# A bias as a one-row product in TensorE, a gather straight into its place, and another order of SyncE's reads

### What does this kernel compute?

```python
def _L0_txt_ref(idx, emb):
    p = _rosa(idx)                       # a predicted token for each place, or -1
    out = emb[jnp.clip(p, 0)]
    return jnp.where((p == -1)[..., None], 0.0, out)

def _L0_attn_ref(x, ...):                # selective scan over the tokens
    ...
    dA = jnp.exp(dt_t[..., None] * A)
    dBx = (dt_t * x_t)[..., None] * B_t[:, None, :]
    h = dA * h + dBx
    y = jnp.einsum('bdn,bn->bd', h, C_t)
    ...

def _L0_ffn_ref(x, ...):
    h = new_gelu(jnp.einsum('bte,he->bth', x, W0) + b0)
    out = jnp.einsum('bth,eh->bte', h, W1) + b1
    return out

h = jnp.concatenate([_L0_tok_ref(x, ...), _L0_txt_ref(x_txt, L0_txt_emb)], axis=1)
h = h + _L0_attn_ref(_layernorm(h), ...)
h = h + _L0_ffn_ref(_layernorm(h), ...)
```

### Which lines change?

Three things change. SyncE issues the same reads in another order: the first chunk of dt is read back before u is written, and the chunks of u and dt alternate. The bias b1 is no longer added by GpSimd; each of the three token tiles of the last projection begins its accumulation with a product of a row of ones (1 x 128) and the bias (1 x 192). The gather of the text embedding goes straight into `h` at j = 3, behind a memset of that place; buffer, copy and their semaphore are gone, and VectorE's statistics wait for the gather.

```diff
@@ -167,7 +167,7 @@
         obuf = sb("obuf", [P, 2, 3, C])
         txt_row = sb("txt_row", [P, 1], I32)
         txt_tok = sb("txt_tok", [P, 1], I32)
-        txt_emb = sb("txt_emb", [P, C])
+        ones_row = sb("ones_row", [1, P])
         stats = sb("stats", [P, 3, 3, 6])
         mv = sb("mv", [P, 3, 3, 2])
         veps = sb("veps", [P, 3, 3])
@@ -207,7 +207,7 @@
         row_ready = sem("row_ready")
         tok_in = sem("tok_in")
         emb_in = sem("emb_in")
-        txt_copied = sem("txt_copied")
+        txt_cleared = sem("txt_cleared")
         h_posted = sem("h_posted")
         x_posted = sem("x_posted")
         stat_done = [sem(f"stat_done{i}") for i in range(3)]
@@ -242,7 +242,6 @@
         o_drained = sem("o_drained")
         g_filled = sem("g_filled")
         g_drained = sem("g_drained")
-        h2b_done = sem("h2b_done")
         y_read = sem("y_read")
         scaled = sem("scaled")
         h2_done = sem("h2_done")
@@ -426,21 +425,26 @@
                     wait_sp(dt_done, a.count(1, 1))
                     for k in range(KD):
                         sp.dma_start(blocks(dt_d, k, 1), dt[:, k, 1:NTOK]).then_inc(dt_saved[k], 16)
+
+                    wait_sp(dt_saved[0], a.count(16, 16))
+                    wait_sp(dA_done, b.count(UNITS, QUADS))
+                    sp.dma_start(dt_rep[:, 0, :], all_states(dt_d, 0)).then_inc(dt_in[0], 16)
                     for chunk in range(CHUNKS):
                         wait_sp(u_in[chunk], b.count(16, 16))
                     wait_sp(u_done, a.count(1, 1))
                     for k in range(KD):
                         sp.dma_start(blocks(u_d, k, 0), u[:, k, :]).then_inc(u_saved[k], 16)
-                    for chunk in range(2):
-
-                        wait_sp(dt_saved[chunk], a.count(16, 16))
-                        wait_sp(dA_done, b.count(UNITS, QUADS * (chunk + 1)))
-                        sp.dma_start(dt_rep[:, chunk, :], all_states(dt_d, chunk)).then_inc(dt_in[chunk], 16)
+                    wait_sp(u_saved[0], a.count(16, 16))
+                    wait_sp(dBx_done, b.count(UNITS, QUADS))
+                    sp.dma_start(u_rep[:, 0, :], all_states(u_d, 0)).then_inc(u_in[0], 16)
+
+                    wait_sp(dt_saved[1], a.count(16, 16))
+                    wait_sp(dA_done, b.count(UNITS, QUADS * 2))
+                    sp.dma_start(dt_rep[:, 1, :], all_states(dt_d, 1)).then_inc(dt_in[1], 16)
+                    wait_sp(u_saved[1], a.count(16, 16))
+                    wait_sp(dBx_done, b.count(UNITS, QUADS * 2))
+                    sp.dma_start(u_rep[:, 1, :], all_states(u_d, 1)).then_inc(u_in[1], 16)
                     wait_sp(dt_saved[2], a.count(16, 16))
-                    for chunk in range(2):
-                        wait_sp(u_saved[chunk], a.count(16, 16))
-                        wait_sp(dBx_done, b.count(UNITS, QUADS * (chunk + 1)))
-                        sp.dma_start(u_rep[:, chunk, :], all_states(u_d, chunk)).then_inc(u_in[chunk], 16)
                     wait_sp(u_saved[2], a.count(16, 16))
                     wait_sp(dBx_done, b.count(UNITS, QUADS * 3))
                     sp.dma_start(u_rep[:, 2, :], all_states(u_d, 2)).then_inc(u_in[2], 16)
@@ -505,6 +509,7 @@
                                          base=EMBED_CHOICES[1] - CH - 1, pattern=[[0, 1]], channel_multiplier=-1))
             link(nc.gpsimd.memset(minus_half[:], -0.5))
             link(nc.gpsimd.memset(pos[:], 0.0))
+            link(nc.gpsimd.memset(ones_row[:], 1.0))
             assert prep[0] == POOL_CONST
 
             pool.wait_ge(pos_in, 16)
@@ -552,20 +557,14 @@
                     elif s.ahead:
                         drive(a, n - UNITS)
                     if j == 0 and s.front:
-                        wait_alone(pool, txt_copied, f.count(1, 0))
+                        wait_alone(pool, emb_in, f.count(16, 0))
                         nc.gpsimd.tensor_copy(txt_row[:], row_table[:, bass.ds(f.index(), 1)]).then_inc(row_ready, 1)
                         nc.gpsimd.memset(txt_tok[:], NO_ROW).then_inc(row_ready, 1)
-                        nc.gpsimd.memset(txt_emb[:], 0.0).then_inc(row_ready, 1)
-                        wait_alone(pool, row_ready, f.count(3, 3))
+                        wait_alone(pool, row_ready, f.count(2, 2))
 
                         pool.indirect_dma_start(txt_tok[:], None, txt_d.rearrange("b (t o) -> (b t) o", o=1),
                                                 bass.IndirectOffsetOnAxis(ap=txt_row[:, 0:1], axis=0),
                                                 bounds_check=NB * NTXT - 1, oob_is_err=False).then_inc(tok_in, 16)
-                    if j == 1 and s.front:
-                        wait_alone(pool, tok_in, f.count(16, 16))
-                        pool.indirect_dma_start(txt_emb[:], None, emb_d,
-                                                bass.IndirectOffsetOnAxis(ap=txt_tok[:, 0:1], axis=0),
-                                                bounds_check=V - 1, oob_is_err=False).then_inc(emb_in, 16)
                     if j == 3 and s.behind:
                         norm(c, 1)
                     if j == 3 and s.scan:
@@ -576,16 +575,21 @@
                         nc.gpsimd.tensor_tensor(h_post[:, b.par], h[:, b.par], beta[:, None, :].broadcast_to([P, 3, C]),
                                                 ALU.add).then_inc(h_posted, 1)
                         nc.gpsimd.tensor_copy(x_post[:], xn[:, b.par]).then_inc(x_posted, 1)
+                    if j == 3 and s.front:
+
+                        wait_alone(pool, h_posted, b.count(1, 1))
+                        nc.gpsimd.memset(h[:, f.par, 2, :], 0.0).then_inc(txt_cleared, 1)
+                        wait_alone(pool, tok_in, f.count(16, 16))
+                        wait_alone(pool, txt_cleared, f.count(1, 1))
+                        pool.indirect_dma_start(h[:, f.par, 2, :], None, emb_d,
+                                                bass.IndirectOffsetOnAxis(ap=txt_tok[:, 0:1], axis=0),
+                                                bounds_check=V - 1, oob_is_err=False).then_inc(emb_in, 16)
                     if j == 4 and s.behind:
                         wait_alone(pool, mixed_done, c.count(3, 3))
                         nc.gpsimd.tensor_tensor(xn2[:], xn2[:], gamma[:, None, :].broadcast_to([P, 3, C]), ALU.mult)\
                             .then_inc(scaled, 1)
                         wait_alone(pool, scaled, c.count(1, 1))
                         nc.gpsimd.tensor_tensor(res[:], xn2[:], h_post[:, c.par], ALU.add).then_inc(h2_done, 1)
-                    if j == 5 and s.front:
-                        wait_alone(pool, emb_in, f.count(16, 16))
-                        wait_alone(pool, h_posted, b.count(1, 1))
-                        nc.gpsimd.tensor_copy(h[:, f.par, 2, :], txt_emb[:]).then_inc(txt_copied, 1)
                     if j == 5 and s.ahead:
 
                         wait_alone(pool, sp_act, a.count(4, 3))
@@ -606,10 +610,6 @@
                             wait_alone(pool, u_saved[k], a.count(16, 0))
                         wait_alone(pool, dt_done, a.count(1, 1))
                         nc.gpsimd.tensor_tensor(u[:], xz[:, a.par, 0:KD], dt[:], ALU.mult).then_inc(u_done, 1)
-                    if j == 9 and s.behind:
-                        wait_alone(pool, xn2_done, c.count(3, 3))
-                        nc.gpsimd.tensor_tensor(res[:], res[:], b1[:, None, :].broadcast_to([P, 3, C]), ALU.add)\
-                            .then_inc(h2b_done, 1)
 
             run(pool, step)
 
@@ -821,12 +821,15 @@
                                                        ident[0:n, 0:n])
                         last.then_inc(full, 1)
 
-                def to_tokens(tiles, bank, x, weights, n):
+                def to_tokens(tiles, bank, x, weights, n, bias=None):
                     for i, t in enumerate(tiles):
                         t0 = TOK[t][0]
+                        y = bank[:, i * C:(i + 1) * C]
+                        if bias is not None:
+                            nc.tensor.matmul(y, ones_row[:], bias[0:1, :], start=True, stop=False)
                         for k in range(n):
-                            last = nc.tensor.matmul(bank[:, i * C:(i + 1) * C], x[:, k, t0:t0 + P], weights[:, k, :],
-                                                    start=(k == 0), stop=(k == n - 1))
+                            last = nc.tensor.matmul(y, x[:, k, t0:t0 + P], weights[:, k, :],
+                                                    start=(bias is None and k == 0), stop=(k == n - 1))
                     return last
 
                 for j in range(UNITS):
@@ -893,10 +896,10 @@
                         pe.wait_ge(gelu_done, c.count(1, 1))
                         if s.scan:
                             pe.wait_ge(y_read, s.batch.count(KD, 2))
-                        to_tokens((0, 1), free_bank(s.batch), gT, w1, KH).then_inc(g_filled, 1)
```

(8 more changed lines are left out.)

### What did one profiled run look like?

How to read it: one execution, slowest core, us unless ns; L and a number is a source line. 1 busy time by engine, 2 the same in 40 slices (tenths; PEclk the granted TensorE clock), 3 DMA queues, 4 the chain that set the end, 5 groups by cost and what they waited for, 6 DMA issues and landing times.

```text
span 4305.9 us, 67840 instructions
## 1 busy us (share of the span) xinstructions
PE 3717.3 (86%) x18213; PEld 2275.7 (53%) x18213; DVE 3847.1 (89%) x3768; ACT 3340.6 (78%) x6023; POOL 3744.3 (87%) x2786
## 2 busy tenths in 40 slices
PE   2788888889889889889889889889888888888886
PEld 2355555555555555555555555555555555555554
DVE  6899989999999999989989989989989999999986
ACT  2587888787787787787788788888887787787784
POOL 3789899889889889889889889889888898898884
PEclk8699999898898898888988988988989999988988
DMA  2332332332332332332332332332333333323320
GB/s 69 124 120 90 127 119 90 125 119 90 126 119 89 127 119 88 128 118 88 128 116 90 128 111 95 128 107 100 128 106 100 128 100 106 128 95 111 123 99 16
DMA packets 187986, 464.60 MB, mean 108 GB/s; under 512 B 23702, under 2 KB 97237, under 8 KB 187953
## 3 DMA queue, kind: packets, MB, share of 16 engines
q1 hardware_dynamic: 182352, 463.54, 32.2%
q0 software_dynamic: 5600, 0.67, 0.2%
HBM read 388.14 MB, written 82.18 MB: 109 GB/s over the span
## 4 chain that ended last, share of the span: by engine, by line
PE 33%; DVE 22%; issue 17%; ACT 14%; POOL 9%; DMA 4%; DVEq 1%; POOLq 0%; ACTq 0%; SPq 0%
PE work L806 15%; DVE states L1018 14%; PE y_ps L788 8%; ACT states L638 6%; POOL big L539 5%; PE work L866 4%; DVE big L1028 3%; DMA big<-u_blocks 2%; PE y_ps L787 2%; ACT xn L645 2%; DMA u_blocks<-u 2%; ACT L745 1%; PE y_ps L828 1%; PE work L820 1%; DVE stats L1008 1%
## 5 line engine op out<-in xcount | busy, mean ns | idle before, releaser
L539 POOL TENSOR_TENSOR big<-big,bcr 128x972 f32<-128x972 f32 x1024 | 2296.8, 2261 | 274.5 <-DMA big<-u_blocks 212.5
L1018 DVE TENSOR_TENSOR_SCAN states<-states,big 128x972 f32<-128x972 f32 x1024 | 2235.2, 2183 | 248.6 <-ACT states L638 183.8
L638 ACT ACTIVATE states<-big,A 128x324 f32<-128x324 f32 x3072 | 1463.7, 524 | 245.7 <-DVE big L1028 236.2
L1028 DVE TENSOR_TENSOR big<-states,bcr 128x972 f32<-128x972 f32 x1024 | 1193.1, 1165 | 80.5
L788 PE MATMUL y_ps<-big,fold 128*32 128x324 f32 x6144 | 919.4, 473 | 206.4 <-DVE big L1028 205.0
L806 PE MATMUL work<-xT,w_in 96*128 96x324 f32 x1536 | 636.5, 564 | 173.3 <-ACT xz L654 171.4
L806 PEld LDWEIGHTS work<-xT,w_in 96*128 96x128 f32 x1536 | 341.6, 237 | 455.9 <-ACT xz L654 207.7
L788 PEld LDWEIGHTS y_ps<-big,fold 128*32 128x32 f32 x6144 | 182.5, 110 | 661.9 <-DVE big L1028 342.2
L806 PE MATMUL work<-x2T,w 96*128 96x324 f32 x1536 | 471.3, 451 | 7.5 <-ACT gT L663 6.8
L806 PEld LDWEIGHTS work<-x2T,w 96*128 96x128 f32 x1536 | 277.7, 190 | 203.5 <-issue 92.6
L828 PEld LDWEIGHTS y_ps<-w,gT 128*128 128x128 f32 x1536 | 361.2, 256 | 23.3 <-issue 8.3
(11 more groups left out here) (131 smaller groups left out, 4600.8 us busy)
## 6 DMA issues: line engine op xcount, KB each, us to landing
big<-dt_blocks SPq DMA_DIRECT2D x256, 486.0 KB, 8.6
big<-u_blocks SPq DMA_DIRECT2D x256, 486.0 KB, 6.9
bcr<-bc_rows SPq DMA_DIRECT2D x128, 648.0 KB, 4.3
img<-img_dram SPq DMA_DIRECT2D x64, 588.0 KB, 3.8
u_blocks<-u SPq DMA_DIRECT2D x192, 162.0 KB
dt_blocks<-dt SPq DMA_DIRECT2D x192, 161.5 KB
out_dram<-obuf SPq DMA_DIRECT2D x64, 147.0 KB
out_dram<-obuf SPq DMA_DIRECT2D x64, 96.0 KB
```

Of the source, the lines that this page charges most:

```text
L539: nc.gpsimd.tensor_tensor(rows3(dBx[:, r, :]), rows3(u_rep[:, chunk, :]), bcr[:, b.par, 0, q, None, :].broadcast_to([P, ROWS, NTOK]), ALU. ...
L638: last = nc.scalar.activation(states[:, buf, t], dt_rep[:, chunk, t], ACT.Exp, scale=A[:, e, q:q + 1])
L1018: nc.vector.tensor_tensor_scan(states[:, buf, 0:UNIT], states[:, buf, 0:UNIT], dBx[:, j % DRIVES, :], 0.0, ALU.mult, ALU.add).then_inc(sca ...
L1028: nc.vector.tensor_tensor(rows3(prod[:, r, :]), rows3(states[:, buf, 0:UNIT]), bcr[:, b.par, 1, q, None, :].broadcast_to([P, ROWS, NTOK]), ...
```

### What were the times without the change?

| | before |
|---|---|
| median of 3 runs | 4308.43 us (4300.08 to 4311.48) |
| profiled execution, its own time | 4307.64 us |
| its span in the profile | 4305.9 us |
| mean granted clock of TensorE | 0.895 |
| PE busy | 3717.3 us (86%) |
| VectorE (DVE) busy | 3847.1 us (89%) |
| ScalarE (ACT) busy | 3340.6 us (78%) |
| GpSimd (POOL) busy | 3744.3 us (87%) |
| chain that ended last | PE 33%, DVE 22%, issue 17%, ACT 14%, POOL 9%, DMA 4% |

### What was expected?

No single engine was taken to bound the roughly 65 us batch: VectorE's scans, then waits through TensorE and ScalarE, with GpSimd at the batch turn. The sum was 4308 - 30 + 6 = 4284 us, range 4235 to 4322.

### What happened to the run time?

New time over old: 1.0526, so slower.

The changed kernel takes 4526.37 us (median of 4 runs, 4521.79 to 4528.88) against 4306.04 us for the kernel before (4 runs): a ratio of 1.0526, 95% interval 1.0501 to 1.0550, some 220 us more. It is slower by 3.4 us in each of the 64 batches.

What follows compares the result with a forecast made beforehand.

Steps and rivals of the forecast that it cites:

- the products cost 1.2 us a batch and stand where TensorE has slack, a charge of 6 us: Last projection on TensorE: three one-row products at 414 ns, 1.2 us a batch, mostly in slack; charged 0.1 us a batch.
- The strongest way to the other side: Added products delay ScalarE's first activations 0.6 us a batch, GpSimd's relief is idle: about 4340 us; slower by over 0.3%: 0.17.
- GpSimd's relief and the earlier read of u would give 30 us: GpSimd loses about 1.75 us a batch; VectorE's wait for it, 49 us in 64 batches, shrinks: some 30 us credited.
- GpSimd's wait for that read was to shrink by 2 to 3 us a batch: At the batch turn, reading u ahead of one dt read should cut GpSimd's 3.1 us wait by 2 to 3 us.
- the middle of a batch runs at half clock and that no single engine bounds it: After VectorE's scans, waits go through TensorE and ScalarE, partly at half clock: eight projections took 4.62 us; no engine bounds.

### Why was the prediction wrong?

The main cause of the measured outcome: the one-row bias product, put first in each tile of the last projection, kept TensorE at 1.2 GHz there for longer, and VectorE waited for the sums 3.7 us a batch (143.0 us in 39 batches). Over the 64 batches of each trace the first two of the three tiles took 9.56 us in the mean, 8.76 us of it at half clock; in the kernel before they took 5.71 us, 3.34 us of it at half clock. 64 times VectorE's wait is 235 us; the kernel became 220 us slower. With the bias back on GpSimd and all else of the change kept it took 4300.63 us. With the same product over 128 rows instead of one it took 4313.71 us, 13 us above the kernel before on its chip, and not 220.

**That the products cost 1.2 us a batch and stand where TensorE has slack, a charge of 6 us: wrong, the step that failed.** It failed by the price first. The 0.9 us that VectorE had waited for these sums in 41 batches said that the slack was enough before, not how large it was; but it was there. In one batch of the kernel before the third tile's sums were ready about 1 us before VectorE took them (TensorE's last product of it ended at 2198.09, VectorE began to read at 2199.26). That would have hidden the 1.2 us of the forecast nearly whole. Products over 128 rows at the same place did cost about that (the first two tiles grew by 0.7 us, 6.40 against 5.71, and the third tile's product took 0.6 us), and with them VectorE waited 2.9 us for these sums in 41 batches. The one-row products made the first two tiles alone longer by 3.9 us a batch (9.56 against 5.71), and that the slack could not hide.

**The price was mis-sized in two ways.** Each product is two instructions (128 products on `y_ps` stand as x256), and in the first two tiles these took 587 ns each, not 414. The larger part was not priced at all: the 24 old instructions beside them went from 414 to 510 ns, 2.1 us a batch by the busy times ((500.3 - 365.6) / 64). That mean of 414 ns, well above the 335 ns of the third tile under full clock, showed ahead of the run that part of the stage went by at half clock, where twelve instructions took 4.1 us in the changed kernel against 2.2 us at the full one. The question to ask was what brings the clock back here, and whether the new instruction does its part in that. It was not asked.

The Trainium skill, "TensorE: Matmul & The Clock Gate", section "Part 1: The HAM clock gate", says that the throttled state is the default and "activity releases the throttle". By that rule a stage that keeps TensorE busy gets its clock back. The trace agrees that there are two levels here, 0.50 and 1.00, and that with full-height products alone the higher one was back within 4 us; but with one-row products among them PE was busy for the whole of 2.00 us in every 2 us row, and the clock stayed at 0.50. Being busy, as the profile counts it, was not enough to release it here.

**The strongest way to the other side, that the added products push ScalarE's first activations of the next batch by 0.6 us a batch while GpSimd's relief is idle time: the direction came, by another path and too small.** It was priced at about 4340 us (0.6 us in each of 64 batches gives 4346). VectorE was hit first and directly, through the output sums. ScalarE's wait for TensorE's logits also rose, from 113.0 us in 41 batches to 142.3 us in 39, 0.9 us a batch. But it was as large with the 128-row products (144.0 us in 41 batches, against 104.5 with the bias back on GpSimd), and that kernel was only 13 us slower than the one before. So this path is not where the 220 us came from; whether it makes those 13 us was not tried. That GpSimd's relief is idle time came true, as the next step shows.

**That GpSimd's relief and the earlier read of u would give 30 us: wrong.** GpSimd did lose 89 us of work. With the gather and the order of reads alone, VectorE's wait for GpSimd fell from 31.6 to 15.7 us in 41 batches, the direction that was forecast, but its wait for ScalarE rose from 133.3 to 151.0 us, and the ratio was 0.9988 (0.9964 to 1.0012). The reading that fits is that a wait for one engine had covered a wait for another that ended just behind it; it is argued from these sums. With the bias taken off GpSimd too and put into 128-row products, the two waits were 18.8 and 146.7 us, again the same sum, and GpSimd spent its free time waiting for the read of u: 147.6 us in 41 batches instead of 92.2. GpSimd's wait for that read was to shrink by 2 to 3 us a batch; by the gather and the order alone it went from 127.2 to 92.2 us in 41 batches, 0.85 us each, and the read itself from 6.9 to 5.3 us (median, issue to landing). Why by no more was not followed up. How the small effects of the gather and of the order divide was not tried.

**That the middle of a batch runs at half clock and that no single engine bounds it: right.** Eight projections took 4.62 us there before, at a granted clock of 0.50 from 2603 to 2607.9 us, and 4.63 us in the changed kernel.

### What carries over to other kernels?

A product added to a stage that starts at half clock is not priced by its own duration. Read the granted clock around the stage first; if it falls there, do not put a one-row product first. Spread the bias over all 128 rows (a matrix of 1/128 against the bias in every partition: 13 us here instead of 220), or put the product behind the full-height ones (23 us here, one run). Neither was faster than the kernel before: what GpSimd gained by losing the addition it spent waiting for a read. And if one engine's waits for two others are close in time, take off what is left of the second before crediting the first: 15.9 us less for GpSimd became 17.7 us more for ScalarE.

### What did the runs show of the hardware?

- One active row and 128 active rows took the same time where the clock was full (373 and 377 ns an instruction in the third tile; the entries were 1 and 1/128), but not the same clock: with one-row products first in the tiles, 8.76 us of the first two tiles went by at 1.2 GHz (mean of 64 batches), in the batch shown while PE was busy without a gap; with 128-row products at the same place it was 3.41 us.
- Under the full clock a single one-row product (0.59 us for its two instructions) did not bring the clock down, neither in the third tile of the changed kernel nor at the end of the tiles, in the batches shown.
- A higher mean clock is not yet a shorter time: with the one-row product last the profile (one run) had 0.906 and 4321.6 us, with the 128-row product 0.888 and 4309.5 us.
- How many rows a product needs between one and 128 to bring the clock back was not tried.
